# Two more tables of a DLRM lookup read in full precision, without a split into high and low parts

## What was changed

The fourth and the fifth table are looked up from the stage in fp32 too; they have no high and low part any more. VectorE's list, ScalarE's list and the waits between masks and gathers are written anew for that, and one transpose of gathered rows stands one lookup earlier in TensorE's list.

```diff
-DIRECT = (0, 1, 2)
+DIRECT = (0, 1, 2, 3, 4)
 SPLIT = [k for k in range(HOT) if k not in DIRECT]
...
-MASK_AFTER_GATHER = {(0, 4): 1, (1, 0): 2, (1, 4): 3, (2, 0): 4, (2, 2): 5, (2, 4): 6, (2, 9): 9, (3, 6): 12, (4, 0): 14}
+MASK_AFTER_GATHER = {(0, 4): 1, (1, 0): 2, (1, 4): 3, (2, 0): 4, (2, 2): 5, (2, 4): 6, (2, 9): 8, (3, 3): 9, (3, 6): 11, (3, 9): 12, (4, 0): 13, (4, 1): 14, (4, 3): 16}
...
-MASKS_AND_LOWS = [("masks", 0, range(8)), ("masks", 1, range(8)), ("masks", 2, range(5)), ("low", 3),
-        ("masks", 2, range(5, 10)), ("low", 4), ("masks", 3, range(2)), ("low", 5), ("masks", 3, range(2, 7)), ("low", 6),
-        ("masks", 3, range(7, 10)), ("masks", 4, range(1)), ("low", 7), ("masks", 4, range(1, 2)), ("low", 8),
-        ("masks", 4, range(2, 5)), ("low", 9), ("masks", 4, range(5, 8)),
+MASKS_AND_LOWS = [("masks", 0, range(8)), ("masks", 1, range(8)), ("masks", 2, range(10)), ("masks", 3, range(6)), ("low", 5), ("masks", 3, range(6, 10)), ("low", 6),
+        ("masks", 4, range(1)), ("low", 7), ("masks", 4, range(1, 3)), ("low", 8), ("masks", 4, range(3, 6)), ("low", 9),
+        ("masks", 4, range(6, 8)),
         ("low", 10), ("low", 11), ("low", 12)]
 
-HIGHS_BEFORE = {1: (3,), 2: (4, 5), 3: (6,), 4: (7,), 5: (8,), 7: (9, 10, 11), 9: (12,)}
+HIGHS_BEFORE = {4: (5, 6), 5: (7,), 6: (8,), 7: (9,), 8: (10,), 9: (11,), 10: (12,)}
...
-GATHER_AFTER = {6: ("mask", 1, 7), 7: ("mask", 2, 1), 8: ("low", 3), 9: ("mask", 2, 5), 10: ("mask", 2, 7),
-        11: ("low", 4), 12: ("low", 5), 13: ("mask", 3, 4), 14: ("low", 6), 15: ("mask", 3, 8),
-        16: ("low", 7), 17: ("low", 8), 18: ("mask", 4, 3), 19: ("low", 9), 20: ("mask", 4, 6),
-        21: ("mask", 4, 7), 22: ("low", 10), 23: ("low", 11), 24: ("lookup", 10), 25: ("lookup", 11), 26: ("lookup", 11),
+GATHER_AFTER = {6: ("mask", 1, 7), 7: ("mask", 2, 1), 8: ("mask", 2, 5), 9: ("mask", 2, 8), 10: ("mask", 3, 0),
+        11: ("mask", 3, 4), 12: ("low", 5), 13: ("mask", 3, 8), 14: ("low", 6), 15: ("low", 7),
+        16: ("mask", 4, 1), 17: ("low", 8), 18: ("mask", 4, 4), 19: ("low", 9), 20: ("mask", 4, 6),
+        21: ("low", 11), 22: ("low", 12), 23: ("low", 12), 24: ("lookup", 10), 25: ("lookup", 11), 26: ("lookup", 11),
         27: ("lookup", 12)}
...
-        ... ("lookup", 6), ("transpose", 0, 0), ("lookup", 7), ("lookup", 8), ("transpose", 0, 1), ("transpose", 0, 2),
+        ... ("lookup", 6), ("transpose", 0, 0), ("lookup", 7), ("transpose", 0, 1), ("lookup", 8), ("transpose", 0, 2),
```

More of the change, by code:

```diff
@@ L130 @@
 WORK = [("spread", 0), ("spread", 1), ("spread", 2), ("spread", 3), ("spread", 4), ("spread", 5), ("spread", 6), ("lookup", 0), ("lookup", 1),
-        ("lookup", 2), ("lookup", 3), ("lookup", 4), ("lookup", 5), ("lookup", 6), ("transpose", 0, 0), ("lookup", 7), ("lookup", 8), ("transpose", 0, 1), ("transpose", 0, 2),
+        ("lookup", 2), ("lookup", 3), ("lookup", 4), ("lookup", 5), ("lookup", 6), ("transpose", 0, 0), ("lookup", 7), ("transpose", 0, 1), ("lookup", 8), ("transpose", 0, 2),
         ("lookup", 9), ("transpose", 0, 3), ("lookup", 10), ("lookup", 11), ("transpose", 0, 4), ("lookup", 12),
```

## What the kernel has to compute

```python
# ids: (2048, 27); 27 tables of 1000 to 125000 rows x 128, fp32
e = stack([tbl_f[ids[:, f]] for f in range(27)], axis=1)        # (2048, 27, 128)
inter = einsum('bfd,bgd->bfg', e, e)                             # all pairs of features
x = inter.reshape(B, 27 * 27)[:, TRIL_IDX]                       # 351 pairs, j < i
z = concatenate([bottom, x, bottom], axis=1)                     # 607 columns
h = maximum(z @ W_top1 + b_top1, 0)                              # 512
h = maximum(h @ W_top2 + b_top2, 0)                              # 256
y = h @ W_top3                                                   # (2048, 1)
```

## Baseline

| what | us |
|---|---|
| time, median of 3 runs | 72.41 (71.81 to 73.88) |
| profiled execution, its own time | 73.15 |
| span of its slowest core (core 7) | 71.3 |
| spans of all cores | 68.4 to 71.3 |
| TensorE busy | 62.6 (88%) |
| VectorE busy | 46.4 (65%) |
| GpSimd busy | 39.9 (56%) |
| ScalarE busy | 37.5 (53%) |

### Profiler output for the unedited kernel

The page is one execution under the profiler, slowest core; times in us unless marked ns, Lnnn a source line. Parts: engine busy times, 40 slices in busy tenths (PEclk is TensorE's granted clock), DMA queues, the critical chain, the costliest instruction groups (busy, mean ns, idle before and its releaser), DMA issues.

```text
span 71.3 us, 1615 instructions; the slowest of 8 cores (68.4 to 71.3 us)
## 1 busy us (share of the span) xinstructions
PE 62.6 (88%) x637; PEld 58.9 (82%) x637; DVE 46.4 (65%) x86; ACT 37.5 (53%) x63; POOL 39.9 (56%) x58
## 2 busy tenths in 40 slices
PE   4999999999289969599998999766998999999990
PEld 4997888889089869599978998745997999999960
DVE  3489999997999998999999301214454783211130
ACT  2489030843558668888697354713955780222120
POOL 3389999838755756458679999884006505300000
PEclk9999999999999999999999999997579999999999
DMA  0978999999998999989889269122000401300000
GB/s 1 97 194 293 283 276 330 308 326 301 322 249 293 300 268 345 333 233 270 222 257 271 65 167 261 39 51 64 5 0 13 98 13 29 85 9 0 0 0 1
DMA packets 5547, 11.90 MB, mean 167 GB/s; under 512 B 1654, under 2 KB 2630, under 8 KB 5539
## 3 DMA queue, kind: packets, MB, share of 16 engines
q1 hardware_dynamic: 4315, 9.73, 46.1%
q0 software_dynamic: 1120, 1.98, 11.7%
q10 hardware_dynamic: 104, 0.08, 0.5%
HBM read 11.40 MB, written 0.00 MB: 160 GB/s over the span
## 4 chain that ended last, share of the span: by engine, by line
PE 64%; POOL 15%; DVE 7%; issue 6%; DMA 3%; ACT 1%
PE col_bank L649 15%; PE mlp_bank L649 14%; PE gram_bank L673 13%; POOL rows L382 13%; PE gram_bank L698 5%; PE mlp_bank L686 4%; DVE parts L559 4%; PE col_bank L662 4%; DVE mask L552 3%; PE col_bank L686 3%; DMA idx<-in_gather_ids 3%; POOL flags L389 2%; PE col_bank L706 1%; PE mlp_bank L662 1%; PE mlp_bank L680 1%
## 5 line engine op out<-in xcount | busy, mean ns | idle before, releaser
L382 POOL DMA_INDIRECT rows<-in_tbl,idx x28 | 31.0, 1107 | 12.0 <-DVE parts L559 7.0
L552 DVE TENSOR_SCALAR mask<-pairs,rowid 128x512 fp32r<-128x512 f32 (+2 forms) x44 | 22.4, 565 | 1.2 <-POOL flags L389 0.5
L466 ACT ACTIVATE parts<-stage 128x1024 fp32r<-128x1024 f32 (+1 forms) x10 | 11.6, 1171 | 8.3 <-DMA stage<-in_hot_tables 7.5
L649 PE MATMUL mlp_bank<-mask,parts 128*128 128x256 f32 x92 | 12.1, 287 | 2.8 <-DVE parts L559 1.7
L649 PEld LDWEIGHTS mlp_bank<-mask,parts 128*128 128x128 f32 x92 | 11.3, 191 | 3.4 <-DVE parts L559 1.9
L559 DVE TENSOR_TENSOR parts<-stage,parts 128x1024 fp32r<-128x1024 f32 (+1 forms) x10 | 13.3, 1347 | 0.0
L649 PE MATMUL col_bank<-mask,parts 128*128 128x256 f32 x88 | 11.6, 286 | 0.7 <-issue 0.7
L649 PEld LDWEIGHTS col_bank<-mask,parts 128*128 128x128 f32 x88 | 10.9, 191 | 0.9 <-issue 0.9
L471 ACT ACTIVATE eT<-col_bank 128x256 f32<-128x256 f32 (+1 forms) x13 | 8.8, 722 | 5.2 <-issue 2.3
L673 PEld LDWEIGHTS gram_bank<-eT 128*58 128x58 f32 x256 | 9.0, 154 | 2.5 <-issue 2.3
L673 PE MATMUL gram_bank<-eT 128*58 128x52 f32 x256 | 9.6, 238 | 1.6 <-issue 1.5
(11 more groups left out here) (56 smaller groups left out, 56.8 us busy)
## 6 DMA issues: line engine op xcount, KB each, us to landing
stage<-in_hot_tables SPq DMA_DIRECT2D x7, 512.0 KB
stage<-in_hot_tables SPq DMA_DIRECT2D x5, 640.0 KB
stage<-in_hot_tables SPq DMA_DIRECT2D x2, 256.0 KB
w<-in_w_pairs SPq DMA_DIRECT2D x2, 256.0 KB
stage<-in_w SPq DMA_DIRECT2D x1, 512.0 KB
rows<-in_tbl,idx POOLq DMA_INDIRECT x28
w<-in_w_bottom_a SPq DMA_DIRECT2D x1, 256.0 KB
stage<-in_w_bottom_b SPq DMA_DIRECT2D x1, 256.0 KB
```

Source lines behind the costliest of these rows:

```text
L382: pool.indirect_dma_start(out=rows_of(h, f), out_offset=None, in_=tables[GATHERED_TABLES[f]], in_offset=bass.IndirectOffsetOnAxis(ap=idx[: ...
L466: nc.scalar.activation(part_of(k, 0), stage_of(k), ACT.Copy).then_inc(high_made, 1)
L552: nc.vector.tensor_scalar(mask_of(n, c), ids_of(ks), row_of(ks[0], c), None, ALU.is_equal).then_inc(masks_made[n], 1)
L649: last = nc.tensor.matmul(out, part_of(k, part)[:, c * D:(c + 1) * D], one_hot, start=(c == 0 and part == 0), stop=(last_chunk and part == ...
```

## On the chip

The edit cost 4.2% of the run time.

The change made the kernel slower: 76.05 us (median of 10 runs, 75.19 to 76.37) against 72.84 us (10 runs), a ratio of 1.042 with a 95% interval of 1.0351 to 1.0488. I had forecast 72.2 us. Medians are of all runs, and ratios leave out those that fell into a second, slower state of the chip, so a ratio can differ a little from the quotient of two medians. In the profiled execution the cores' spans are 71.2 to 73.8 us, against 68.4 to 71.3 before; core 7 is the slowest in both, and its rows are shown where no core is named.

What follows compares the result with a forecast made beforehand. TensorE was taken to set the pace in the first two thirds, except where VectorE's low parts are late. About 3.1 us added, against closing gaps, put the lookups' end at 43.7 against 43.9 us: 72.2 us, range 71.0 to 73.5.

Steps and rivals of the forecast that it cites:

- TensorE's added passes and what they absorb: TensorE's lookups: exact fourth and fifth tables add about 3.1 us, absorbed by idle gaps; sixth table starts about 1.7 us later.
- the 1.68 us gap: TensorE idle ahead of a split lookup, ended when VectorE's low part is done; forecast to be gone.
- The three gaps it named: TensorE idle ahead of three split lookups, 1.68, 0.73 and 0.35 us: first gone, second and part of third absorbed.
- a gain of 0.2 us at the lookups' end: TensorE's lookups end at 43.7 against 43.9 us, making the whole kernel 0.2 us less.
- The low parts' times: VectorE: sixth table's low part ready near 23.1 us, seventh's 26.5, tenth's 34.9, eleventh's 37.4, each just when TensorE needs it.
- three lookups, the last gathers and the pairs stay as they are: Kernel's end, after the eleventh table's low part: nothing there changes, with lookups ending at 43.7 against 43.9 us.
- The wait for the sixth high part: ScalarE makes it only after copying the fourth lookup's result, near 20.4 us, though the table had landed by 18.7.
- The slower case: Low parts each some 0.4 us late as VectorE waits for gathers; four such gaps make 74.0 us; chance of slower 0.21.
- Stages freed later: Table loads into the stages: freeing stages later delays little, since the loads lag their issue already; no size given.

## Review

### Why the prediction was wrong

The measured time rose by 4.2%, from 72.84 to 76.05 us, because the last gathers were issued late, by 2.7 us on the slowest core and 2.3 to 3.6 on the eight, and the end of the pair steps follows them. On cores 0 to 3 the last transposes and pair steps wait for the gathered rows. On the slowest core no transpose waits for them, but the pair steps ran in pieces until about 0.5 us after the last gather's end (48.94 us before, 51.68 after); why is not shown. The gathers were late because VectorE, whose steps release them, was held up twice: 2.08 us for the sixth table's high part, which ScalarE made only after copying the fourth lookup's result, and 1.43 us for a gather that had started under a low part. With both waits removed or cut, and the last gathers' waits as before, the changed kernel took 72.96 us, a ratio of 0.9992 (0.992 to 1.0065) to the kernel before.

- **TensorE's added passes and what they absorb.** The prediction set about 3.1 us of added passes against gaps that would close. The size of a pass was right (0.220 us measured, 0.221 forecast), and the 1.68 us gap closed. From start to start a pass took 0.214 us, so the sixth table's lookup began at 23.27 us, 0.9 earlier than forecast; 0.34 of that is an earlier first lookup. The three gaps it named come to 2.76 us, less than the passes, so a gain of 0.2 us at the lookups' end does not follow from them. The trace of the kernel before has a fourth, which the prediction did not count: 0.74 us at 29.36 us, ended by a low part that was done at 29.26. With five exact tables in the old order the kernel took 72.94 us, 0.996 of the time before (0.9889 to 1.0031). So on its own this term comes to nothing that can be measured, as the forecast had it.
- **The low parts' times.** The first two came as forecast: the sixth table's at 22.9 us (23.1 forecast), the seventh's at 26.25 (26.5). The tenth table's was ready at 35.7 instead of 34.9, as VectorE stood 1.43 us ahead of one of its last masks, for the 17th gather. TensorE then idled 1.05 us. The pair steps began 0.6 us later on the slowest core, and between 0.1 earlier and 1.1 later on the others, not 0.2 earlier.
- **The step that failed** is the statement that from the lookups' end on, "three lookups, the last gathers and the pairs stay as they are". I had followed VectorE's delays to TensorE, which had slack for most of them, and had not followed them to GpSimd, whose gathers wait for the same masks and low parts. The 21st gather started 1.24 us later and, under two low parts, took 2.66 us instead of 1.05; the 22nd ended at 42.27 instead of 39.53 us, and all behind it were as late. The kernel before, with nothing changed but its last gathers made 3.2 to 4.5 us late, took 76.68 us against 72.77. With the sixth and seventh high parts one step earlier, the pair steps began 0.6 to 1.3 us earlier than in the kernel before on every core, and the kernel was still slower, 74.78 us: the end follows the gathers and not the lookups.
- **The wait for the sixth high part** was seen in the forecast (its start near 20.4 us; 20.11 measured) and priced at nothing, since TensorE came to that table later still. That same run, with this high part and the next one step earlier on ScalarE, is 1.3 us below the change.
- **The slower case** named VectorE's waits for gathers, and one of them was there: without the wait for the 17th gather the kernel took 74.47 us, 1.6 less than the change. But it priced them as four gaps of 0.4 us on TensorE, 74.0 us, instead of as lateness of the gathers that follow. (Added to the forecast of 72.2 us, four such gaps give 73.8; 74.0 comes from the time before.)
- **The waits written anew for the 22nd to 24th gather** do not count by themselves: with them as before, and all else changed, the kernel took 76.11 us.
- **The clock** added to it on some cores. On core 2 the last four pair steps took 4.53 us instead of 3.62 after TensorE had idled 1.07 and 1.53 us for gathered rows; the granted clock was 0.50 between 54 and 56 us, the lower of its two levels. On the slowest core these steps took 3.62 us in both. No run took the clock apart from the lateness.
- **Stages freed later** delayed nothing that shows, as forecast: in the changed kernel no row of TensorE or ScalarE waits for a table's load.

### What to carry to other kernels

When an engine's step releases work on two others, follow a delay of that step to both: slack on the busier one says nothing of the other. Before accepting that an engine's idle time is free, look which chain at the end of the kernel has no slack, and walk back from it. Here it was the gathers: TensorE already waited 0.71 us for them on core 2 before the change. Look at more than one core for it: the slowest core's rows named no gather at all. After taking work out of a hand-paced order, try the old order less that work first: here it cost nothing, while the rewritten one cost 3.1 us.

### What the runs showed of the hardware

A gather that begins while VectorE makes a low part lasts until about 0.8 us after the low part has ended. In the change, the 17th gather ended at 31.86 us, after a low part that ended at 29.56 + 1.48 = 31.04; the 21st at 40.10, after 36.93 + 2.35 = 39.28; the 22nd at 42.27, after 40.23 + 1.23 = 41.46. With VectorE idle a gather took 0.95 us. Gathers that began ahead of the low part mostly escaped: the 21st in the kernel before began at 36.20 us, 0.17 ahead of one, and took 1.05. On core 2 of the change one that began 0.30 us ahead took 2.34 all the same. The change lost twice by it: the 17th gather held up VectorE, which waited for it, and the 21st and 22nd held up the end. This is read from the traces, where it holds on core 7 in the other runs too; no run isolated it.

The Trainium skill, "SBUF — State Buffer", section "Who interferes with whom", says that a VectorE instruction with two SBUF inputs contends with a GpSimd instruction that reads SBUF. The low parts have two SBUF inputs, the gathers take their indices from SBUF, and these ends agree. The same section tells of a probe in which such an instruction did not stall a DMA; for these gathers the measurement decides, 2.66 us against 0.95.
